# Twelve row buffers, second-layer weights read in place, and newly dealt attention slots in a transformer block on one core

## The chip, the cores and the metric

The kernel runs on one core of a Trainium2 chip (one program, one launch). The metric is the time of an execution on the device in microseconds (us). The engines are TensorE (PE, matmuls; PEld its weight loads), VectorE (DVE), ScalarE (ACT), GpSimd (POOL) and SyncE (SP), which only issues transfers here. Each has its own instruction stream; they meet at semaphores that the kernel writes out by hand.

## What is computed

A block of a transformer with modulation and a mixture of experts, for x of 16 batches, 256 positions, 128 features; 16 heads of 8; 8 experts with 512 hidden units, two for each position. From the reference:

```python
mod = (_silu(L0_c) @ L0_wmod).reshape(L0_c.shape[0], 6, 1, -1)
sa, ca, ga, sb, cb, gb = (mod[:, i] for i in range(6))
ga = (2 * (ga >= 0) - 1) * jnp.maximum(jnp.abs(ga), 0.25)   # gb alike
h = _layernorm(x, axis=-1) * (1 + ca) + sa
x = x + ga * _L0_attn_ref(h, ...)      # q, k, v, rope, causal softmax, Wo and bo
h = _layernorm(x, axis=-1) * (1 + cb) + sb
x = x + gb * _L0_ffn_ref(h, ...)       # top 2 of 8 experts, their shares normalised
# an expert: gelu_tanh(h @ w_fc[e] + b_fc[e]) @ w_proj[e] + b_proj[e]
```

## The kernel before

All 16 batches stay on the chip. The program has two parts that overlap at their seam.

**Attention, in steps of twelve slots.** `steps(emit)` walks t from -2 to 17, and each engine's `emit` walks the same twelve slots n (UNITS = 12). In step t PE multiplies queries by keys of batch t once to find each row's maximum (L1483 and what follows it, one unit per slot; DVE reduces it at L1228), and again, seven slots later, with the maxima taken off, for ACT's exponential (L822), POOL's causal cut (L695) and the product with the values (L1542). The same step runs the layer norm of batch t + 2 (`z`), the projections and the rotary turn of batch t + 1 (`turned_a`, `turned_b` on DVE, L1168; their sum `roped` on POOL, L703; its high part on ACT, and `low`, what remains of it, on DVE, L1175), and Wo, residual and second layer norm of batch t - 2. High and low parts of the queries and keys go into stacked operands by transfers that SP issues; the last of them follow `low`, and the next step's first matmul needs them.

**Which slot does what** is written out by hand: tables (`USES`, `PV_AT`, `HEADS_OUT_AT`, `SORT_AT`, `PAD_AT`) and comparisons `n == ...` in each `emit`. The small matmuls of a step share three PSUM banks (`misc`), dealt by `USES` and `BANK`. Pairs of batches are routed to experts in even steps (`routes()`: `find_top`, `find_at`, `find_gap`, `find_hot`, `choose` on DVE and what follows), and their rows written in expert order to DRAM by POOL's indirect transfers in odd steps (`sorts()`, L630).

**Residual.** DVE adds the bias bo to the Wo product, multiplies by the gate, and adds x (L1208, L1212, L1217); POOL copies the result to its place (L717).

**Experts, in row tiles of 128 rows.** Batches 0 to 11 make 55 tiles and 12 to 15 make 23; 78 in all, and the first 16 of them lie within the steps, from slot 8 of t = 16. For tile m: SP loads the rows into row buffer m modulo RING (`load_row`, RING = 6; the load of a buffer waits until the result of its previous tile has been sent), PE transposes them (L1405), ACT copies, PE runs four up matmuls (L1414), ACT four gelus (L785), PE four down matmuls (L1421), DVE weights the result (`weighted`, L987), POOL sends the rows to their places (`send`, L682, an indirect transfer). DVE also copies the expert's first-layer (`stage`, L978) and second-layer weights (L979) into one of three staging buffers, at an address that it reads as a number into a register (L977). PE's order in a tile is up of the next tile, transposition of the one after it, down of this one. The middle tiles run in loops over rounds of six tiles on each engine, the others are written out. POOL also sorts the rows of the last four batches between its sends, and ACT computes one exponential for the last pair's routing (L804).

**Finals.** Results come back batch by batch (`load_pairs`), DVE sums and gates (L996 and L1003), POOL adds x (L762), SP stores pairs of batches (L559).

## Time and profile before

| | us |
|---|---|
| runs | 678.11, 681.41, 683.73 (median 681.41) |
| the profiled execution, and its span | 683.58, 681.5 |
| PE busy, DVE, POOL, ACT (of the span) | 513.6 (75%), 433.8 (64%), 354.8 (52%), 307.6 (45%) |
| granted TensorE clock, mean | 0.904 of full |

Times in a trace count from the start of the span. A row of the timeline has start, duration, engine, source line, operation, output <- inputs, and in brackets the idle time before it and what ended it; an `x2` behind it joins repetitions. Times of one kind of instruction are in nanoseconds in the views by line. The chain of waits is the chain of work that ended last, in order of time.

### The profile page before, as it was taken

Reading aid. Unit: us, or ns where it says so; the run is one execution under the profiler, and the core shown is the slowest. Engines: PE = TensorE matmul, PEld = TensorE weight load, DVE = VectorE, ACT = ScalarE, POOL = GpSimd, SP = SyncE. Lnnn points to the kernel's source line nnn. Section 1 sums busy time; section 2 is a strip of 40 time slices with the busy share of each in tenths; the row PEclk is TensorE's granted clock in tenths of the full one; section 3 lists DMA queues with packets and bytes.
Section 4 is the critical chain, followed back from the end, with each engine's and each line's share of the span. In section 5 each row is a group of like instructions: output and inputs, shape, how many; then the busy total and the mean of one; then the engine's idle time right before and its main releaser. Section 6 shows DMA issues by size and latency. Waiting matters only on the chain.

```text
span 681.5 us, 13270 instructions
## 1 busy us (share of the span) xinstructions
PE 513.6 (75%) x3982; PEld 401.2 (59%) x3982; DVE 433.8 (64%) x1263; ACT 307.6 (45%) x865; POOL 354.8 (52%) x484
## 2 busy tenths in 40 slices
PE   0536888888779779779778877769778877799960
PEld 0424556556556557457556555459668766798850
DVE  3426787586795796797787787646544634446742
ACT  0003544344444444444443444447457555567740
POOL 8102344333862853854863855845843655535651
PEclk9958999698898798899989799869989999989995
DMA  3033134414324324425424523112211222215532
GB/s 106 18 87 110 54 74 113 117 58 143 106 85 129 107 79 135 110 67 143 139 75 104 136 72 85 53 33 56 62 52 44 64 65 62 60 33 151 153 108 91
DMA packets 70059, 60.32 MB, mean 89 GB/s; under 512 B 10297, under 2 KB 63165, under 8 KB 70000
## 3 DMA queue, kind: packets, MB, share of 16 engines
q1 hardware_dynamic: 63920, 49.55, 26.6%
q0 software_dynamic: 5056, 9.54, 4.2%
q10 hardware_dynamic: 1024, 0.53, 0.4%
q8 instruction: 28, 0.46, 0.3%
q14 instruction: 31, 0.25, 0.1%
HBM read 25.40 MB, written 13.03 MB: 56 GB/s over the span
## 4 chain that ended last, share of the span: by engine, by line
PE 32%; DVE 22%; issue 13%; POOL 10%; DMA 9%; ACT 5%; another core or an unknown queue 4%; SPq 4%; DVEq 1%; POOLq 0%; ACTq 0%
PE ps_sc L1414 6%; DVE maxima L1228 5%; PE ps_pv L1542 3%; PE ps_max L1421 3%; DMA q_stacks<-shift_t 3%; DVE z L971 3%; PE ps_pv L1421 2%; POOL sorted_rows L630 2%; POOL probs L695 2%; PE ps_sc L1515 2%; PE ps_sc L1511 2%; PE misc L1557 2%; ACT after_k L785 2%; DMA results<-after_k,row_in 2%
## 5 line engine op out<-in xcount | busy, mean ns | idle before, releaser
L822 ACT ACTIVATE probs<-ps_sc 128x512 f32<-128x512 f32 x192 | 114.4, 596 | 207.0 <-PE ps_sc L1511 116.6
L1228 DVE TENSOR_REDUCE maxima<-ps_max 128x2 f32<-128x512 f32 (+1 forms) x192 | 131.1, 684 | 95.7 <-PE ps_max L1492 53.1
L695 POOL TENSOR_SCALAR_AFFINE_SELECT probs<-probs 128x512 f32<-128x512 f32 x128 | 81.4, 641 | 83.5 <-ACT probs L822 82.8
L682 POOL DMA_INDIRECT results<-after_k,row_in x78 | 77.6, 995 | 83.3 <-DVE after_k L987 59.5
L1414 PE MATMUL ps_sc<-x_in,after_k 128*128 128x128 f32 x624 | 91.4, 292 | 27.6 <-ACT x_in L791 16.0
L1414 PEld LDWEIGHTS ps_sc<-x_in,after_k 128*128 128x128 f32 x624 | 80.6, 202 | 33.6 <-ACT x_in L791 19.0
L785 ACT ACTIVATE after_k<-ps_sc,after_k 128x128 f32<-128x128 f32 x312 | 98.7, 374 | 1.4 <-PE ps_sc L1414 0.7
L1542 PE MATMUL ps_pv<-probs,v_wides 128*32 128x256 f32 (+1 forms) x1024 | 62.5, 368 | 22.9 <-POOL probs L695 22.8
L630 POOL DMA_INDIRECT sorted_rows<-rows,slots x64 | 64.9, 1014 | 15.8 <-issue 11.3
L1511 PE MATMUL ps_sc<-q_stacks,k_diags 128*128 128x256 f32 x256 | 68.1, 350 | 3.2 <-DMA q_stacks<-shift_t 2.7
L978 DVE COPY after_k<-wfc_s 128x644 f32 x78 | 40.3, 516 | 31.4 <-issue 31.3
L791 ACT ACTIVATE x_in<-ps_max 128x128 f32<-128x128 f32 x78 | 21.7, 278 | 77.7 <-PE ps_max L1405 41.8
L1542 PEld LDWEIGHTS ps_pv<-probs,v_wides 128*32 128x32 f32 x1024 | 28.8, 118 | 47.4 <-POOL probs L695 27.2
L1490 PE MATMUL ps_max<-k_diags,q_stacks 128*128 128x512 f32 x128 | 56.0, 438 | 0.7 <-DVE maxima L1228 0.6
L1511 PEld LDWEIGHTS ps_sc<-q_stacks,k_diags 128*128 128x128 f32 x256 | 43.9, 210 | 5.5 <-DMA q_stacks<-shift_t 4.2
L1421 PE MATMUL ps_pv<-after_k 128*128 128x128 f32 x312 | 43.8, 285 | 3.6 <-ACT after_k L785 3.5
L1515 PE MATMUL ps_sc<-q_stacks,k_diags 128*128 128x128 f32 x256 | 46.4, 308 | 0.0
L1421 PE MATMUL ps_max<-after_k 128*128 128x128 f32 x312 | 43.8, 285 | 0.9 <-ACT after_k L785 0.8
L1524 PE MATMUL misc<-ident_s,shifts 128*128 128x128 f32 x128 | 27.9, 303 | 21.7 <-DVE shifts L1244 21.6
L733 POOL TENSOR_SCALAR var_eps<-moments 128x2 f32<-128x2 f32 x16 | 3.6, 224 | 75.9 <-DVE moments L962 75.9
L1515 PEld LDWEIGHTS ps_sc<-q_stacks,k_diags 128*128 128x128 f32 x256 | 37.8, 212 | 8.8 <-issue 8.6
L1421 PEld LDWEIGHTS ps_pv<-after_k 128*128 128x128 f32 x312 | 39.7, 199 | 5.0 <-ACT after_k L785 3.8
(160 smaller groups left out, 1016.1 us busy)
## 6 DMA issues: line engine op xcount, KB each, us to landing
k_diags<-k_stack SPq DMA_DIRECT2D x64, 128.0 KB
row_in<-sorted_rows SPq DMA_DIRECT2D x78, 65.0 KB
k_stack<-high SPq DMA_DIRECT2D x32, 128.0 KB
q_stacks<-high SPq DMA_DIRECT2D x32, 128.0 KB
gate_now<-gate_rows SPq DMA_DIRECT2D x16, 256.0 KB, 4.0
x_in<-in_x SPq DMA_DIRECT2D x16, 128.0 KB, 3.1
k_stack<-low SPq DMA_DIRECT2D x16, 128.0 KB
q_stacks<-low SPq DMA_DIRECT2D x16, 128.0 KB
```

The lines of the kernel that those rows point to most:

```text
L630: nc.gpsimd.indirect_dma_start(sorted_dram, bass.IndirectOffsetOnAxis(ap=slots[:, n, k:k + 1], axis=0), rows[:, FOUR * (p % 2) + n, :], No ...
L682: nc.gpsimd.indirect_dma_start(result_dram, bass.IndirectOffsetOnAxis(ap=row_in[u][:, D + 1:D + 2].bitcast(U32), axis=0), y_out[u], None, ...
L695: nc.gpsimd.affine_select(four, four, [[0, 4], [1, P]], ALU.is_ge, 0.0, base=0, channel_multiplier=-1).then_inc(S["causal_done"], 1)
L785: nc.scalar.activation(act[u % 2][:, hc, :], ps_sc[u % 2][:, hc * P:(hc + 1) * P], ACT.Gelu_apprx_tanh, bias=staged[u % 3][:, HID + hc:HID ...
L822: nc.scalar.activation(probs[:, g % 2, c], ps_sc[u % 2][:], ACT.Exp, scale=SCALE).then_inc(S["exp_done"], 1)
L1228: nc.vector.tensor_reduce(to, of, AX, ALU.max).then_inc(S["max_done"], 1)
L1414: last = nc.tensor.matmul(ps_sc[u % 2][:, hc * P:(hc + 1) * P], staged[u % 3][:, hc * P:(hc + 1) * P], row_t[u % 2], start=True, stop=True)
L1421: last = nc.tensor.matmul(ps_y[u % 2][:, 0:D], act[u % 2][:, hc, :], staged_proj[u % 3][:, hc, :], start=(hc == 0), stop=(hc == HC - 1))
L1490: nc.tensor.matmul(bank[:], q[:, g, P:T], ks[:, g, w:w + 2, :].rearrange("p w k -> p (w k)"), start=True, stop=False, skip_group_check=True)
L1511: last = nc.tensor.matmul(bank[:, n * T:(n + 1) * T], ks[:, g, 2 * c + n, 0:P], q[:, g, :], start=True, stop=True)
L1515: last = nc.tensor.matmul(bank[:, w * P:(w + 1) * P], ks[:, g, w, P:T], q[:, g, P:T], start=True, stop=True)
L1542: last = nc.tensor.matmul(ps_pv[ROWS * w:ROWS * (w + 1), a * P:T], vw[:, a, 4 * g + w, :], both[:, w, :] if a == 0 else later[:, w, :], st ...
```

## The change

- RING goes from 6 to 12 (row buffers and result buffers), and all loops over rounds are written out tile by tile.
- The second-layer weights are no longer copied: the down matmuls read `wproj_s` at an address that PE computes from the expert's number, which it loads itself. The first three tiles use one PSUM bank between tiles 0 and 1 (`y_bank`), so PE waits for DVE there.
- The attention slots are dealt anew. The gate is multiplied into Wo (`wo_gated`, on POOL in slot 8), the gate times the bias is added to x ahead of time (on POOL in slot 11), so the residual is one operation of DVE, written to its place.
- On DVE the routing operations move from slots 0 to 4 to slots 7 and 8, `turn_with` from 1 and 2 to 2 and 3, the normalisation of `z` from 3 to 5, `low` from 5 to 6, `divide` from slot 11 to slot 0 of the next step; on ACT the high part from 4 to 5 and the exponential of the routing from 5 to 8; on POOL `rope_sum` from 3 to 4.
- The last pair's routing exponential is a power on POOL instead of an exponential on ACT.
- Results are loaded per batch with a semaphore each, the last four batches' from the queues of SP and ACT, and the last four batches are stored one by one. The weights of Wo, its bias and the router are loaded at the start.

The core of the diff:

```diff
-RING = 6
+RING = 12
...
 USES = {
-    0: [('sh3', -1), ('qk', 1)],
-    1: [('rot', 1), ('attnT', -2)],
-    3: [('sh0', 0), ('wo', -2)],
-    5: [('zT', 2)],
-    6: [('sh1', 0)],
+    0: [('sh3', -1)],
+    1: [('attnT', -2), ('qk', 1)],
+    2: [('rot', 1)],
+    3: [('wo', -2), ('sh0', 0)],
+    6: [('sh1', 0), ('zT', 2)],
...
-PV_AT = {11: (0, 0), 2: (1, -1), 5: (2, -1), 8: (3, -1)}
+PV_AT = {0: (0, -1), 3: (1, -1), 6: (2, -1), 9: (3, -1)}
...
+        def y_bank(m):
+            return ps_y[0] if m < 2 else ps_y[m % 2]
...
+            def load_row(m):
+                at = sp.value_load(tile_at[:, m:m + 1], min_val=0, max_val=SORTED_TILES - 1)
+                if m >= RING:
+                    sent(sp, m - RING)
...
+                    if n == 8 and s.has(-1):
+                        nc.gpsimd.tensor_tensor(wo_gated[:], wo_s[:], gate_now[(s.t - 1) % 2][:, 0:D], ALU.mult).then_inc(S["wo_ready"], 1)
+                    if n == 11 and s.has(-1):
+                        nc.gpsimd.tensor_tensor(xr, xr, gate_now[(s.t - 1) % 2][:, 4 * D:5 * D].rearrange("p (o d) -> p o d", o=1).broadcast_to(wide),
+                                                ALU.add).then_inc(S["xres_ready"], 1)
...
-                        nc.gpsimd.tensor_copy(x1[:, s.t - 2], x1_now[:]).then_inc(S["x1_kept"], 1)
...
-                nc.vector.tensor_copy(staged_proj[u % 3].rearrange("p c d -> p (c d)"),
-                                      wproj_s[:, bass.ds(e, 1)].rearrange("p o c d -> p (o c d)")
...
-                    nc.vector.tensor_tensor(proj_b[:], misc[BANK["wo"]][:, 0:T].rearrange("p (a d) -> p a d", a=TILES),
-                                            bias, ALU.add).then_inc(S["wo_bias"], 1)
-                    nc.vector.tensor_tensor(proj_g[:], proj_b[:], gate, ALU.mult).then_inc(S["wo_gated"], 1)
-                    nc.vector.tensor_tensor(x1_now[:], proj_g[:], x_res[s.t % 2][:], ALU.add).then_inc(S["x1_done"], 1)
+                    s.wait(dve, S["xres_ready"], -2, 1, 1)
+                    nc.vector.tensor_tensor(x1[:, s.t - 2], misc[BANK["wo"]][:, 0:T].rearrange("p (a d) -> p a d", a=TILES),
+                                            x_res[s.t % 2][:], ALU.add).then_inc(S["x1_done"], 1)
...
+            def down(m):
+                e = pe.value_load(expert_of[:, m:m + 1], min_val=0, max_val=EXPERTS - 1)
+                pe.wait_ge(S["gelu_done"], (m + 1) * HC)
                 for hc in range(HC):
+                    last = nc.tensor.matmul(y_bank(m)[:, 0:D], act[m % 2][:, hc, :],
+                                            wproj_s[:, bass.ds(e, 1), hc, :].rearrange("p o d -> p (o d)"),
                                             start=(hc == 0), stop=(hc == HC - 1))
```

What the change makes of the order on DVE, from slot 3 of a routing step on. Before (`maxima` are the units of this step, `turned_b` the rotary turn, `top_at`, `gap`, `top_f`, `hot`, `chosen` the routing, `proj_b` to `x_now` the residual):

```order
L1168 SCALAR_TENSOR_TENSOR turned_b<-misc,bias_t,rope_t 128x256 x2
L1049 TENSOR_TENSOR gap<-top 128x4
L1051 CAST top_f<-top_at 128x8
L1228 TENSOR_REDUCE maxima<-ps_max 128x4
L1056 TENSOR_TENSOR hot<-route_s,top_f 128x64
L971 TENSOR_SCALAR z<-x_in,moments,rstd 128x128 x2
L1228 TENSOR_REDUCE maxima<-ps_max 128x2
...
L1228 TENSOR_REDUCE maxima<-ps_max 128x2
L1242 TENSOR_SCALAR shifts<-maxima 128x2x4
L1244 SCALAR_TENSOR_TENSOR shifts<-maxima,shifts 128x2x4
L1175 TENSOR_TENSOR low<-roped,high 128x512
L1228 TENSOR_REDUCE maxima<-ps_max 128x4
```

After, in the same place (the residual is `x<-misc,x_res`):

```order
L1208 TENSOR_REDUCE maxima<-ps_max 128x4
L1159 SCALAR_TENSOR_TENSOR turned_b<-misc,bias_t,rope_t 128x256 x2
L1208 TENSOR_REDUCE maxima<-ps_max 128x2
L1196 TENSOR_TENSOR x<-misc,x_res 128x256
L956 BN_STATS stats<-x 128x6 x2
L959 BN_AGGR moments<-stats 128x2 x2
L1208 TENSOR_REDUCE maxima<-ps_max 128x2
L1222 TENSOR_SCALAR shifts<-maxima 128x2x4
L1224 SCALAR_TENSOR_TENSOR shifts<-maxima,shifts 128x2x4
L968 TENSOR_SCALAR z<-x_in,moments,rstd 128x128 x2
L1208 TENSOR_REDUCE maxima<-ps_max 128x4
L1166 TENSOR_TENSOR low<-roped,high 128x512
```

Of the routing nothing stands ahead of `low` any more, two residual operations are gone, and `low` comes one slot later.

On PE, one tile of the expert phase. Before (`ps_sc` is the up product, `ps_max` with `row_in` the transposition, `ps_pv` the down product of the tile):

```order
L1409 REGISTER_ALU
L1414 MATMUL ps_sc<-x_in,after_k 128x128 x4
L1405 MATMUL ps_max<-ident_s,row_in 128x128
L1419 REGISTER_ALU
L1421 MATMUL ps_pv<-after_k 128x128 x4
```

After:

```order
L1381 MATMUL ps_sc<-x_in,after_k 128x128 x4
L1372 MATMUL ps_max<-ident_s,row_in 128x128
L1386 TENSOR_LOAD expert_of
L1386 ISA x2
L1389 ISA
L1389 MATMUL ps_pv<-wproj_s,after_k 128x128
L1389 ISA
L1389 MATMUL ps_pv<-wproj_s,after_k 128x128
L1389 ISA
```

PE now loads the expert's number behind the transposition and writes an address ahead of each down matmul, which are no longer one run of four.

On POOL, an attention step from `roped` on. Before:

```order
L703 TENSOR_TENSOR roped<-turned_a,turned_b 128x512
L695 AFFINE_SELECT probs<-probs 128x512
L713 TENSOR_SCALAR var_eps<-moments 128x2
L716 TENSOR_TENSOR rstd<-var_eps,half_s 128x2
L717 COPY x<-x_now 128x256
L695 AFFINE_SELECT probs<-probs 128x4x128
L695 AFFINE_SELECT probs<-probs 128x512
L721 TENSOR_TENSOR row_scaled<-z,gate_now 128x256
L728 TENSOR_TENSOR rows<-row_scaled,gate_now 128x2x128
```

After:

```order
L688 AFFINE_SELECT probs<-probs 128x512
L696 TENSOR_TENSOR roped<-turned_a,turned_b 128x512
L717 TENSOR_SCALAR var_eps<-moments 128x2
L720 TENSOR_TENSOR rstd<-var_eps,half_s 128x2
L688 AFFINE_SELECT probs<-probs 128x4x128
L688 AFFINE_SELECT probs<-probs 128x512
L724 TENSOR_TENSOR row_scaled<-z,gate_now 128x256
L731 TENSOR_TENSOR rows<-row_scaled,gate_now 128x2x128
L709 TENSOR_TENSOR wo_gated<-wo_s,gate_now 128x128
L688 AFFINE_SELECT probs<-probs 128x4x128
L688 AFFINE_SELECT probs<-probs 128x512
L713 TENSOR_TENSOR x_res<-x_res,gate_now 128x256
```

`roped` stands one slot later, the copy of `x` is gone, and two products with the gate stand behind the rows of the next layer.

## Rows read from the trace of the kernel before

**Rows 1.** Timeline, PE and DVE: first maxima matmul of steps, and `low`.

```profile
110.92 0.44 PE L1483 MATMUL ps_max<-k_diags,q_stacks 128*128 128x512 f32 x1
...
290.50 0.44 PE L1483 MATMUL ps_max<-k_diags,q_stacks 128*128 128x512 f32 x1
...
304.63 0.69 DVE L1175 TENSOR_TENSOR low<-roped,high 128x512 fp32r<-128x512 f32 x1
...
315.83 0.44 PE L1483 MATMUL ps_max<-k_diags,q_stacks 128*128 128x512 f32 x1
...
328.70 0.68 DVE L1175 TENSOR_TENSOR low<-roped,high 128x512 fp32r<-128x512 f32 x1
...
339.44 0.45 PE L1483 MATMUL ps_max<-k_diags,q_stacks 128*128 128x512 f32 x1
...
413.25 0.44 PE L1483 MATMUL ps_max<-k_diags,q_stacks 128*128 128x512 f32 x1
```

**Rows 2.** Busy time by window: window, length, PE, PEld, DVE, ACT, POOL, clock, DMA.

```profile
44.60:450.00 405.40, 327.00 (x2566) 228.98 (x2566) 302.46 (x885) 173.29 (x384) 219.37 (x326) 0.90 0.34 97
600.00:622.00 22.00, 21.97 (x178) 21.00 (x178) 12.25 (x31) 16.23 (x60) 9.73 (x10) 0.96 0.30 84
```

**Rows 3.** Timeline, DVE: `weighted` of tiles 0, 12, 51, 60 and 77.

```profile
458.24 0.35 DVE L987 SCALAR_TENSOR_TENSOR after_k<-ps_max,row_in,x_in 128x128 f32<-128x128 f32 x1 [6.38 <-PE ps_max L1421]
...
486.68 0.35 DVE L987 SCALAR_TENSOR_TENSOR after_k<-ps_max,row_in,x_in 128x128 f32<-128x128 f32 x1 [0.34 <-issue]
...
602.88 0.35 DVE L987 SCALAR_TENSOR_TENSOR after_k<-ps_pv,row_in,x_in 128x128 f32<-128x128 f32 x1 [1.25 <-PE ps_pv L1421]
...
621.38 0.35 DVE L987 SCALAR_TENSOR_TENSOR after_k<-ps_max,row_in,x_in 128x128 f32<-128x128 f32 x1 [0.50 <-PE ps_max L1421]
...
659.58 0.35 DVE L987 SCALAR_TENSOR_TENSOR after_k<-ps_pv,row_in,x_res 128x128 f32<-128x128 f32 x1 [0.61 <-PE ps_pv L1421]
```

**Rows 4.** Chain of waits, middle tiles: start, us, what.

```profile
513.98 1.28 ACT L804
...
526.62 3.90 DMA results<-after_k,row_in
```

**Rows 5.** Timeline, POOL: a send and the sorting transfer behind it.

```profile
548.08 0.97 POOL L682 DMA_INDIRECT results<-after_k,row_in  x1 [1.73 <-DVE after_k L987]
549.35 1.02 POOL L630 DMA_INDIRECT sorted_rows<-rows,slots  x1 [0.30 <-issue]
```

**Rows 6.** Views by line: count, min/median/max in ns, first and last start.

```profile
L977 DVEq FUSED_REGOPS  x102: 57/190/206, 447.8 to 654.2; - x102
L977 DVEq TENSOR_LOAD <-expert_of x78: 287/304/811, 447.2 to 653.9; - x78
...
L1419 PEldq FUSED_REGOPS  x6: 37/37/37, 555.7 to 632.7; - x6
...
L977 DVEq TENSOR_LOAD <-expert_of x1: 294/294/294, 571.2 to 571.2; - x1
...
L979 DVE COPY after_k<-wproj_s x1: 419/419/419, 571.2 to 571.2; 128x512 f32 x1
```

**Rows 7.** Timeline, DVE and POOL in t=10 and t=11.

```profile
298.74 1.40 DVE L1056 TENSOR_TENSOR hot<-route_s,top_f 128x64 f32<-128x64 f32 x1
...
322.73 2.42 DVE L971 TENSOR_SCALAR z<-x_in,moments,rstd 128x128 f32<-128x128 f32 x2
...
323.79 1.26 POOL L703 TENSOR_TENSOR roped<-turned_a,turned_b 128x512 f32<-128x512 f32 x1
...
326.11 0.43 DVE L1212 TENSOR_TENSOR proj_g<-proj_b,gate_now 128x256 f32<-128x256 f32 x1
...
329.90 0.67 DVE L971 TENSOR_SCALAR z<-x_now,moments,rstd 128x128 f32<-128x128 f32 x2
330.50 0.68 DVE L1228 TENSOR_REDUCE maxima<-ps_max 128x2 f32<-128x512 f32 x1
```

**Rows 8.** Timeline, DVE: the first final behind the last tile.

```profile
666.84 0.42 DVE L996 TENSOR_TENSOR after_k<-probs 128x256 f32<-128x256 f32 x1 [6.91 <-DMA probs<-results]
```

More of the change, by code:

```diff
@@ L598, in _ @@
+            for n in range(GROUP_PAIRS[0]):
+                store(PAIR * n, PAIR)
+            for m in range(ALL_ROW_TILES - RING, ALL_ROW_TILES):
+                sent(sp, m)
+            for b in range(GROUP_B[0], B, 2):
+                load_results(sp, b)
+            for b in range(GROUP_B[0], B):
+                store(b, 1)
+            sp.wait_ge(S["written"], 16 * (GROUP_PAIRS[0] + GROUP_B[1]))
         @block.gpsimd
@@ L762, in final @@
                 nc.gpsimd.tensor_tensor(x1[:, b], y_gated[b % 2], x1[:, b], ALU.add).then_inc(S["final_done"], 1)
-            for i in range(FIRST_ROUNDS + 1, ROUNDS):
-                for u in range(RING):
-                    send(i, u)
-                    if u % 3 != 2:
-                        final(4 * (i - FIRST_ROUNDS - 1) + 2 * (u // 3) + u % 3)
+            for m in range(TILES_IN - 1, ALL_ROW_TILES):
+                send(m)
+                sort_by_tile(m)
+                if m == CHOOSE_AT:
+                    pool.wait_ge(S["gap_done"], PAIRS)
+                    nc.gpsimd.tensor_tensor(gap_exp[:], euler[:], gap[:], ALU.pow).then_inc(S["gap_exp_done"], 1)
+                b = final_after(m)
+                if b is not None:
+                    final(b)
             for b in range(GROUP_B[0], B):
@@ L1016, in first_tile @@
                 dve.wait_ge(S["loaded_c"], 16 * (2 * EXPERTS + 2))
-                for u in range(3):
-                    stage(0, u)
+                for m in range(3):
+                    stage(m)
             last = Step(4 + PAIR * (PAIRS - 1))
@@ L1327, in emit @@
                     elif m >= 0:
-                        tile(*round_of(m))
+                        tile(m)
             steps(emit)
-            for n in range(TILES_IN, LONE * RING):
-                tile(*round_of(n))
+            for n in range(TILES_IN, ALL_ROW_TILES):
+                tile(n)
                 if n == TOP_AT:
@@ L1363, in _ @@
                             list_step(1, step)
-            dve.wait_ge(S["expert_done"], 2)
-            with dve.Fori(LONE, FIRST_ROUNDS + 1) as i:
-                for u in range(RING):
-                    tile(i, u)
-            for i in range(FIRST_ROUNDS + 1, ROUNDS):
-                for u in range(RING):
-                    tile(i, u)
-                    if u % 3 != 2:
-                        final(4 * (i - FIRST_ROUNDS - 1) + 2 * (u // 3) + u % 3)
+                b = final_after(n)
+                if b is not None:
+                    final(b)
             for b in range(GROUP_B[0], B):
@@ L1434, in tile @@
                     pe.wait_ge(S["y_done"], ALL_ROW_TILES - 2)
-                if isinstance(i, int) and i * RING + u == 1:
+                if m in (1, 2):
+                    pe.wait_ge(S["y_done"], m)
+                if m == 3:
                     pe.wait_ge(S["heads_done"], B * 4)
-                down(i, u)
+                down(m)
             def first_tile():
@@ L1625, in emit @@
                     elif m >= 0:
-                        tile(*round_of(m))
+                        tile(m)
             steps(emit)
-            for n in range(TILES_IN, LONE * RING):
-                tile(*round_of(n))
-                if n == RANK_AT:
+            for m in range(TILES_IN, ALL_ROW_TILES):
+                tile(m)
+                if m == RANK_AT:
                     rank(PAIRS - 1, misc[BANK["router"]])
-            with pe.Fori(LONE, ROUNDS - 1) as i:
-                for u in range(RING):
-                    tile(i, u)
-            for u in range(RING):
-                tile(ROUNDS - 1, u)
 def kernel(**inputs):
```

378 lines of the change are left out of this document (161 added, 217 removed), and 1 row of the table freed.

## The prediction

> **What bounds the kernel now.** I read the busy time by stretch first. Step t is one of the eighteen rounds of twelve slots; an attention step of the steady part starts with its first score matmul for maxima on PE (t=3, t=10, t=11, t=12 and t=15 are shown) [rows 1]. Twelve steps, t=3 to t=14, take 413.25 − 110.92 = 302.33 us, 25.19 each; the even step t=10 takes 25.33 and the odd t=11 takes 23.61. In the whole attention stretch PE is busy 327.00 of 405.40 us, DVE 302.46, POOL 219.37, at a granted TensorE clock of 0.90 of full (2.4 GHz) [rows 2]: nothing is full, so something serial sets the pace. The DVE timeline shows it. `low` (the last operand of the next batch's queries and keys) starts 304.63 − 290.50 = 14.13 us into t=10 and 328.70 − 315.83 = 12.87 us into t=11; the next step's first matmul follows 315.83 − 304.63 = 11.20 and 339.44 − 328.70 = 10.74 us later [rows 1], the time SP needs to issue the stacking transfers behind `low` and have them land. So a step is "DVE up to `low`" plus about 10.75 us of transfers.
>
> The row tiles come next. `weighted`, DVE's last operation on a tile, marks them: tile 0 at 458.24, tile 12 at 486.68, tile 51 at 602.88, tile 60 at 621.38, tile 77 at 659.58 [rows 3]. That is 28.44 us for the first 12 (2.37 each, beside the end of attention), 116.20 for the next 39 (2.98), 18.50 for nine (2.06), 38.20 for the last 17 (2.25). Around the nine at 2.06, PE is busy 21.97 of 22.00 us, at a clock of 0.96 [rows 2]. So 2.06 is PE's own price of a tile, and the slower tiles are held up by something else. The chain of waits names it: a result's way out takes 3.90 us after its issue, then a row load of the same buffer follows, and once ACT loads a table for 1.28 us [rows 4]. With six buffers a tile's load waits for the result of six tiles earlier; POOL sends results in one queue with the sorting of later rows, two such transfers 549.35 − 548.08 = 1.27 us apart [rows 5].
>
> **The change, part by part.** The sum starts from the profiled execution's 683.58 us (span 681.5 and 2.1 around it), 2.2 above the median 681.41.
>
> *Row buffers, 6 to 12.* A load now waits for the result of twelve tiles earlier: 12 × 2.06 = 24.7 us of cover instead of 12.4, and a turn of 15 us (six tiles of some 2.5) fits only in the first. POOL can be late by several us in the stretch where it sorts too. Tiles 12 to 50 go from 2.98 towards 2.06.
>
> *Second-layer weights in place.* DVE loses 78 copies, one a tile; the one shown takes 419 ns [rows 6]. That helps the last 17 tiles, where DVE's copies stand beside the finals: from 2.25 to 2.06. For it PE must read the expert's number itself. DVE does this today: 304 ns for the register load and 190 for the register operation behind it; PE's own register operation takes 37 ns [rows 6]. Per tile on PE: 0.30 + 0.19 + four address writes of 0.04 = 0.65 us. PE's queue holds matmuls ahead of it: the load stands behind four up matmuls and a transposition, about half of the tile's 2.06 us, so 0.65 is covered if the sequencer runs ahead of the array. On DVE it does: at 571.2 a register load starts beside the start of an earlier tile's copy [rows 6]. I take 0 exposed; bounds 0 and 0.65 a tile.
>
> *Expert sum.* 12 × 2.3 = 27.6, 65 × 2.06 = 133.9, 1.4 for tiles 1 and 2, which share one PSUM bank and wait for DVE, 1.0 for POOL's lag at the change of group: 163.9, against 659.58 − 458.24 = 201.34. **−37.4.** The ACT table load of 1.28 us and its return, gone because POOL makes the last exponential, are in it.
>
> *Attention slots.* Ahead of `low` in an odd step: two of the three residual operations go (0.43 each) and one more maximum of 0.68 comes (`low` is one slot later) [rows 7]: 12.87 − 0.86 + 0.68 = 12.69, and 10.74 behind it give 23.43. In an even step the routing operations go behind `low` too; counting `hot` alone, 1.40 [rows 7], 14.13 − 0.86 + 0.68 − 1.40 = 12.55, and with 10.75 it is 23.3. Behind `low` they stand in slots that wait for transfers, and cost nothing as long as they fit there: five maxima (3.4), `hot`, and the small ones beside them leave several of the 10.75 us. PE, with 327.00 us over sixteen batches, 20.4 each at today's clock, is near but not the bound. So 23.5 for all: 12 × (23.5 − 25.19) = **−20.3**; the first four steps, where `low` moves back a slot and nothing else is gained, +0.8 each: **+3.2**. Bounds: 22.0 − 25.19 in all twelve, −38.3 (case D below), and 0.
>
> *Gate and bias folded.* POOL loses a copy and gets a product over 128x128 and one over 128x256 columns, a quarter and a half of `roped`, whose 128x512 takes 1.26 [rows 7]: 0.32 + 0.63. POOL is busy 219.37 of 405.40 us [rows 2], so it is hidden; what it can do is hold DVE. Where `roped` runs on POOL, `z`, begun 1.06 earlier, lasts 2.42 us for the pair against 0.67 elsewhere [rows 7]. The Trainium skill, SBUF — State Buffer, section "SBUF: two separate sides", says that VectorE and GpSimd take their shared port pair as an exclusive lock for a whole instruction; the trace agrees with the 2.42. By that rule alone the two new POOL operations could add up to 0.95 us to each of twelve steps, +11.4, and the moved `roped` could free as much. I take 0: they stand behind `low`, in the slots with slack.
>
> *Start and end.* One more DVE operation and a wider gate table at the start, +0.4; the first sorted rows arrive a little later on POOL's queue in t=15 and t=16, +0.6. After tile 77 the first final waits 6.91 us for its loads [rows 8]; those go now over two queues and per batch, the last stores too: **−2.3**, between 0 and −4. The unrolled loops I put at 0.
>
> Sum: 683.6 − 20.3 + 3.2 − 37.4 + 1.0 − 2.3 = 627.8; less the 2.2 by which the profiled run stands above its median: **626**.
>
> **The rivals.** *A, PE pays for the register reads.* If the sequencer doesn't run ahead, 0.65 us × 65 = +42.3, 668; half exposed, 647. For it: each down matmul has its own address write in front. Against: the DVE row. *B, slower:* the register load waits until the array is empty, and each tile pays drain and refill on top of it. From 627.8 to 683.6 are 55.8 us, 0.72 a tile over 77 tiles: that decides. At 1.1 us a tile (0.65 and another 0.45 for the refill, a guess between 0 and one tile's second half) it is +85, 711. Nothing in the trace shows a PE register load. *C, attention gains nothing:* the waits return behind `low`, because routing and the folded products, with the lock above, make DVE late in slots 7 to 11; the step stays at 25.2: 626 + 20 = 646. For it: PE idles in routing steps and `hot` was stalled beside POOL. *D, attention gains more:* the odd step loses `z`'s stall (2.42 − 0.67 = 1.75, to 21.7), the even one the small routing operations ahead of `low`, which I put at 1.0 together (to 22.3): 22.0 for all, 626 − 18 = 608. *The change doesn't do what it says:* the ring was not the limit and POOL's queue is: tiles 12 to 50 hold 39 sends and 18 sorts and pads, 57 × 1.27 = 72.4 us, against 80.3 for 39 × 2.06. POOL is not the bound, by that, though close; if it is, about 10 us are lost, 636, inside my forecast's own range.
>
> **How the numbers follow.** Forecast 0.55 (own range 613 to 640), C 0.16, D 0.12, A 0.09 (half of it, 0.04, still faster by over 1%, which is about what this kernel's measurement can tell from no change; 0.05 within it), B 0.08. Range 604 to 658: it takes in C, D and A half exposed, and leaves out B, A in full and 0.05 beyond D, 0.18. Faster by over 1%: 0.55 + 0.16 + 0.12 + 0.04 = 0.87; within 1%: 0.05; slower: 0.08.
>
> **What would show it.** The start of each step's first maxima matmul: 23.5 apart where I am right, 25.2 for C, 22 for D; `low` under 13 us into every step, and the next start 10.7 behind it. `weighted` every 2.06 us from tile 13 to 77, with PE busy all the time; A and B show as gaps on PE between the transposition and the first down matmul of every tile, and as PE's sequencer in the chain of waits. Row loads no longer follow a result's way out in the chain. DVE's `hot` at 0.2 to 0.4 us. The prediction is wrong if steps don't shorten where `low` comes earlier, if PE's own price of a tile grows, or if POOL's queue sets the middle tiles.

## The result and the profile after

The changed kernel takes 664.22 us (median of ten, 657.17 to 670.67) against 683.24 for the kernel before, a ratio of 0.970 (95% interval 0.965 to 0.976): faster by 3.0%, 19 us, where 56 were forecast and 604 to 658 given. Its profiled execution has a span of 661.5 us, 20.0 less than before. By stretch, from the timelines of both (predicted terms from the sum, put on the same stretches):

| stretch | before | after | predicted | measured |
|---|---|---|---|---|
| start to the first maxima matmul of t=3 | 110.92 | 114.80 | +3.6 | +3.9 |
| t=3 to t=15, twelve steps | 302.33 | 289.50 | −20.3 | −12.8 |
| t=15 to tile 0 weighted | 44.99 | 47.30 | +0.6 | +2.3 |
| tiles 0 to 12 | 28.44 | 32.02 | +0.6 | +3.6 |
| tiles 12 to 51 | 116.20 | 105.56 | −34.9 | −10.6 |
| tiles 51 to 77 | 56.70 | 50.83 | −3.1 | −5.9 |
| behind tile 77 | 21.92 | 21.49 | −2.3 | −0.4 |

Two thirds of what is missing, 24 of 36 us, lies in tiles 12 to 51. `weighted` of tiles 0, 12, 51, 60 and 77, the rows that answer to [rows 3]:

```profile
451.60 0.35 DVE L982 SCALAR_TENSOR_TENSOR after_k<-ps_max,row_in,x_in 128x128 f32<-128x128 f32 x1 [7.25 <-PE ps_max L1389]
...
483.62 0.35 DVE L982 SCALAR_TENSOR_TENSOR after_k<-ps_max,row_in,x_in 128x128 f32<-128x128 f32 x1 [1.93 <-PE ps_max L1389]
...
589.18 0.35 DVE L982 SCALAR_TENSOR_TENSOR after_k<-ps_pv,row_in,x_in 128x128 f32<-128x128 f32 x1 [1.32 <-PE ps_pv L1389]
...
606.59 0.35 DVE L982 SCALAR_TENSOR_TENSOR after_k<-ps_max,row_in,x_in 128x128 f32<-128x128 f32 x1 [0.80 <-issue]
...
640.01 0.35 DVE L982 SCALAR_TENSOR_TENSOR after_k<-ps_pv,row_in,x_res 128x128 f32<-128x128 f32 x1
```

Busy time by window (window, length, PE, PEld, DVE, ACT, POOL, clock, DMA share, GB/s), for the attention stretch, tiles 12 to 51, and the late tiles:

```profile
45.10:450.00 404.90, 325.91 (x2587) 228.26 (x2588) 279.03 (x854) 175.39 (x397) 229.04 (x342) 0.91 0.36 101
483.62:589.18 105.56, 86.23 (x675) 79.69 (x675) 37.74 (x118) 62.43 (x236) 61.63 (x67) 0.97 0.24 60
...
590.00:640.00 50.00, 49.40 (x422) 47.55 (x420) 31.08 (x73) 39.48 (x149) 33.62 (x37) 1.00 0.48 138
```

The late tiles came out as forecast or better, 50.83 / 26 = 1.96 us each with PE busy all the time. In the middle a tile still takes 2.71 and PE is idle 19 of 105.56 us, with twelve buffers. Ring and load are not late there: the load of tile 35 is issued at 515.7, here in the view by line (count, min/median/max in ns, first and last start), and its transposition runs at 533.35.

```profile
L554 SPq DMA_DIRECT2D row_in<-sorted_rows x1: 338/338/338, 515.7 to 515.7; - x1
```

Nor were they late before: with six buffers, in tiles 12 to 51 of the kernel before, PE waited for a row load once, 0.5 us (a view of waits: us in total, times, longest).

```profile
PE ps_max L1405 <- DMA row_in<-sorted_rows: 0.5, 1, 0.5
```

What is late shows in the timeline. POOL issues four indirect transfers with little or no pause; PE transposes tile 15 at 484.48 and runs tile 13's down product behind it, done by 485.7; but ACT copies the transposition 3.5 us after it, and DVE weights tile 13 2.5 us after it, both within 0.1 us of each other, and both about 0.7 us after POOL has issued the last transfer (`remote` is an event that the profile doesn't place):

```profile
482.21 0.96 POOL L625 DMA_INDIRECT sorted_rows<-rows,slots  x1 [0.30 <-issue]
483.47 0.98 POOL L675 DMA_INDIRECT results<-after_k,row_in  x1 [0.30 <-issue]
484.75 0.99 POOL L675 DMA_INDIRECT results<-after_k,row_in  x1 [0.30 <-issue]
...
486.35 0.99 POOL L625 DMA_INDIRECT sorted_rows<-rows,slots  x1 [0.28 <-issue]
...
484.48 0.27 PE L1372 MATMUL ps_max<-ident_s,row_in 128*128 128x128 f32 x1
...
488.02 0.28 ACT L791 ACTIVATE x_in<-ps_max 128x128 f32<-128x128 f32 x1 [3.98 <-remote]
...
488.12 0.35 DVE L982 SCALAR_TENSOR_TENSOR after_k<-ps_pv,row_in,x_in 128x128 f32<-128x128 f32 x1 [3.21 <-remote]
```

I call this a late signal: ACT's copy over 0.7 us behind the end of the transposition. After tile 8 there are 15 of them in the changed kernel and 12 in the kernel before, all at tiles 11 to 51, where POOL sorts and pads between its sends, and none behind. The waits of DVE in tiles 12 to 51 (us in total, times, longest) come to 50 us before the weighting:

```profile
DVE after_k L982 <- PE ps_max L1389: 21.5, 15, 3.5
DVE after_k L982 <- remote: 17.0, 6, 3.2
...
DVE after_k L982 <- PE ps_pv L1389: 11.2, 8, 3.7
```

In the attention steps, first maxima matmuls and `low`, which answer to [rows 1] (t=3, t=8, `low` of t=8, t=9, `low` of t=9, t=15):

```profile
114.80 0.47 PE L1452 MATMUL ps_max<-k_diags,q_stacks 128*128 128x512 f32 x1 [1.97 <-DMA k_diags<-k_stack]
...
234.19 0.47 PE L1452 MATMUL ps_max<-k_diags,q_stacks 128*128 128x512 f32 x1 [2.06 <-DMA k_diags<-k_stack]
...
248.06 0.68 DVE L1166 TENSOR_TENSOR low<-roped,high 128x512 fp32r<-128x512 f32 x1
...
258.05 0.46 PE L1452 MATMUL ps_max<-k_diags,q_stacks 128*128 128x512 f32 x1 [0.96 <-DMA k_diags<-k_stack]
...
270.44 0.89 DVE L1166 TENSOR_TENSOR low<-roped,high 128x512 fp32r<-128x512 f32 x1
...
404.30 0.47 PE L1452 MATMUL ps_max<-k_diags,q_stacks 128*128 128x512 f32 x1 [0.91 <-DMA k_diags<-k_stack]
```

A step of the changed kernel is "DVE up to `low`" plus the transfers: 13.87 + 9.99 in t=8, and 12.39 for `low` of t=9. In the kernel before it was not: no step from t=3 to t=14 began with a wait of PE for these transfers. PE lost its time inside the steps, most of all to POOL's `probs` and DVE's `shifts`; only since the change does it wait for the transfers (waits of PE in t=3 to t=14, the first two before, the last one after):

```profile
PE ps_pv L1542 <- POOL probs L695: 18.2, 14, 2.3
PE misc L1524 <- DVE shifts L1244: 17.4, 16, 1.9
...
PE ps_max L1452 <- DMA k_diags<-k_stack: 21.5, 13, 2.1
```

Odd steps came out as worked out (`low` after 12.39 us for 12.69); the even ones are 1.3 us over their 12.55. In t=8 PE runs the first microseconds at the lower of its two levels (1.2 GHz), in t=9 it doesn't (windows of six us from the start of t=8 and of t=9; the clock is the number behind POOL's count):

```profile
234.00:240.00 6.00, 5.81 (x36) 3.94 (x37) 3.06 (x11) 1.59 (x4) 1.79 (x4) 0.72 0.54 180
258.00:264.00 6.00, 5.80 (x44) 4.23 (x44) 4.42 (x17) 2.15 (x6) 2.07 (x6) 1.00 0.52 168
```

The difference goes with the clock, not with the step being even. Run e10 (below) leaves the attention steps as they are, and its trace has even steps of both kinds: t=6 begins at full clock and has `low` after 195.00 − 182.43 = 12.57 us, t=8 begins at 0.74 and has it after 242.16 − 228.38 = 13.78.

```profile
182.43:188.43 6.00, 5.99 (x44) 4.21 (x44) 4.47 (x15) 2.55 (x7) 3.41 (x5) 1.00 0.56 175
228.38:234.38 6.00, 6.00 (x37) 3.94 (x38) 3.35 (x11) 1.79 (x5) 1.87 (x4) 0.74 0.51 176
...
195.00 0.67 DVE L1171 TENSOR_TENSOR low<-roped,high 128x512 fp32r<-128x512 f32 x1
...
242.16 0.67 DVE L1171 TENSOR_TENSOR low<-roped,high 128x512 fp32r<-128x512 f32 x1
```

The thirteen traces with these attention slots agree: in the even steps t=4 to t=12 `low` comes after 12.57 us where the first six run at full clock (median of 27), after 13.86 where they run at 0.72 to 0.74 (25), after 15.2 at about 0.5 (13); in odd steps after 12.39, 13.56 and 15.04. A wait of PE of 2 us stands ahead of both kinds (t=13 here waits 2.00 us and begins at full clock), so the wait alone does not decide the clock; no run shows what does, and none set the clock by itself. PE was not at the lower level for longer than before: about 34 us of these twelve steps against 61, where it fell in the middle of steps (both worked out from windows of one us).

What DVE saved, it now waits for PE. Groups of DVE in t=3 to t=14 (busy, mean ns, idle ahead): `hot` was 1201 ns in these steps before and is 219, `z` of the input 982 and is 430, but the four-column maxima wait 32.3 us for PE where they waited 13.6. Two other routing operations grew where `hot` shrank (`top_f` from 165 to 468 ns, `gap_den` from 318 to 665).

```profile
L1208 DVE TENSOR_REDUCE maxima<-ps_max 128x4 f32<-128x512 f32 x48 | 32.9, 685 | 32.3 <-PE ps_max L1454 32.3
...
L968 DVE TENSOR_SCALAR z<-x_in,moments,rstd 128x128 f32<-128x128 f32 x22 | 8.5, 430 | 0.0
L1047 DVE TENSOR_TENSOR hot<-route_s,top_f 128x64 f32<-128x64 f32 x6 | 1.3, 219 | 0.0
```

PE's register reads cost what was put down for them, and are covered (view by line; ns):

```profile
L1386 PEldq TENSOR_LOAD <-expert_of x78: 296/302/943, 446.2 to 637.5; - x78
L1386 PEldq FUSED_REGOPS  x78: 151/151/165, 446.7 to 637.8; - x78
```

### The profile page after: what moved, and what is told of

Its sections match the earlier page's. It is cut to its first block, busy times and chain, and to the rows that moved or that the text cites. A ratio compares the mean times of both kernels' runs of the same rounds, so it can differ in the third digit from the quotient of the medians.

```text
span 661.5 us, 13283 instructions
## 1 busy us (share of the span) xinstructions
PE 504.8 (76%) x3982; PEld 392.6 (59%) x3982; DVE 383.1 (58%) x1153; ACT 301.6 (46%) x862; POOL 365.3 (55%) x502
## 4 chain that ended last, share of the span: by engine, by line
PE 39%; SPq 16%; DVE 13%; DMA 9%; issue 7%; ACT 5%; POOL 5%; another core or an unknown queue 3%; DVEq 0%; POOLq 0%; ACTq 0%
PE ps_sc L1381 8%; DMA k_diags<-k_stack 7%; PE ps_max L1389 5%; SPq L503 5%; PE misc L1555 5%; SPq L515 5%; SPq L495 4%; PE ps_pv L1511 4%; PE ps_pv L1389 3%; DVE maxima L1208 3%; ACT after_k L785 3%; PE ps_max L1452 2%; SPq L504 2%; DVE z L968 2%
## 5 line engine op out<-in xcount | busy, mean ns | idle before, releaser
L1208 DVE TENSOR_REDUCE maxima<-ps_max 128x2 f32<-128x512 f32 (+1 forms) x192 | 131.0, 684 | 108.3 <-PE ps_max L1454 55.6
L688 POOL TENSOR_SCALAR_AFFINE_SELECT probs<-probs 128x512 f32<-128x512 f32 x128 | 83.3, 656 | 55.2 <-ACT probs L819 54.0
L1381 PE MATMUL ps_sc<-x_in,after_k 128*128 128x128 f32 x624 | 88.1, 286 | 21.1 <-ACT x_in L791 10.7
L1381 PEld LDWEIGHTS ps_sc<-x_in,after_k 128*128 128x128 f32 x624 | 79.0, 199 | 25.1 <-ACT x_in L791 19.4
L1452 PE MATMUL ps_max<-k_diags,q_stacks 128*128 128x512 f32 x64 | 31.4, 491 | 38.6 <-DMA k_diags<-k_stack 37.9
L1459 PE MATMUL ps_max<-k_diags,q_stacks 128*128 128x512 f32 x128 | 53.4, 417 | 0.2 <-DVE maxima L1208 0.2
L1389 PE MATMUL ps_max<-wproj_s,after_k 128*128 x320 | 48.1, 296 | 2.5 <-ACT after_k L785 1.3
L1389 PEld LDWEIGHTS ps_max<-wproj_s,after_k 128*128 128x128 f32 x320 | 41.1, 201 | 7.7 <-issue 5.7
L1484 PE MATMUL ps_sc<-q_stacks,k_diags 128*128 128x128 f32 x256 | 44.0, 296 | 0.3 <-ACT probs L819 0.3
L1480 PEld LDWEIGHTS ps_sc<-q_stacks,k_diags 128*128 128x128 f32 x256 | 43.5, 208 | 0.9
L1389 PE MATMUL ps_pv<-wproj_s,after_k 128*128 x304 | 41.1, 278 | 1.0 <-issue 0.6
L1389 PEld LDWEIGHTS ps_pv<-wproj_s,after_k 128*128 128x128 f32 x304 | 36.9, 191 | 2.5 <-issue 1.9
```

Source lines behind the costliest of these rows:

```text
L688: nc.gpsimd.affine_select(four, four, [[0, 4], [1, P]], ALU.is_ge, 0.0, base=0, channel_multiplier=-1).then_inc(S["causal_done"], 1)
L1208: nc.vector.tensor_reduce(to, of, AX, ALU.max).then_inc(S["max_done"], 1)
L1381: last = nc.tensor.matmul(ps_sc[m % 2][:, hc * P:(hc + 1) * P], staged[m % 3][:, hc * P:(hc + 1) * P], row_t[m % 2], start=True, stop=True)
L1389: last = nc.tensor.matmul(y_bank(m)[:, 0:D], act[m % 2][:, hc, :], wproj_s[:, bass.ds(e, 1), hc, :].rearrange("p o d -> p (o d)"), start=( ...
L1452: nc.tensor.matmul(bank[:].rearrange("p (w k) -> p w k", w=4), q[:, g, 0:P], ks[:, g, :, 0:P], start=True, stop=False, skip_group_check=True)
L1459: nc.tensor.matmul(bank[:], q[:, g, P:T], ks[:, g, w:w + 2, :].rearrange("p w k -> p (w k)"), start=True, stop=False, skip_group_check=True)
```

## The experiments

Three theories on tiles 12 to 51. **R**, as predicted: with six buffers the loads waited for results, and the rest is small. **S-each**: every indirect transfer that POOL issues beside the tiles, beyond a tile's own send, costs the tiles over a microsecond. **S-run**: what costs is two or more indirect transfers issued back to back, because PE's signals to ACT and DVE come late then. All edits are on the changed kernel; "us slower" is by medians against its 664.2, and the ratios are to the kernel before in the same round, with 95% intervals (the changed kernel: 0.970, 0.965 to 0.976). The two disagree by up to 10 us (e14, e16), so a difference of a few us is read from a stretch of the profile. Tiles 12 to 51 take 104.5 to 108.6 us in the twelve profiles that leave them as in the changed kernel, its own 105.6 among them; tiles 51 to 77 take 50.5 to 51.5 where nothing is edited in or beside them.

**e1, six buffers again.**

```diff
-RING = 12
+RING = 6
...
-                if n >= 0 and rest == 0:
+                if 0 <= n < GROUP_PAIRS[0] and rest == 0:
```

> The changed kernel with six row buffers instead of twelve, all else kept. Theory R (as predicted: with six buffers the loads waited for results): the middle tiles 12 to 51 go from 105.6 us back towards the 116 of before, so 8 to 12 us slower than the changed kernel, about 672 to 676. Theory S (the middle tiles are held by something that POOL's sorting transfers bring with them, whatever the ring; in the changed kernel a row load is issued some 17 us before its transposition and still the tile stalls): within 3 us of the changed kernel, 661 to 667.

672.5 us, 0.987 (0.982 to 0.993): 8 slower, where R wanted 8 to 12 and S less than 3. The number is R's, the place is not: tiles 12 to 51 take 108.4 us, 2.9 more, which is within the spread of runs that leave them alone, and tiles 51 to 77 take 56.9, 6.1 more. There results are loaded behind the rows, and the edit moves these loads six tiles forward too, as their place is counted from RING; which of the two costs the 6.1 is not shown. So the ring is worth at most some 4 us by these profiles (108.4 against the lowest 104.5) in the stretch for which 35 had been counted.

**e2, sixteen sorting transfers more, where none belong.**

```diff
+                if 53 <= m < 69:
...
+                    nc.gpsimd.indirect_dma_start(
+                        spare_dram[k % 4], bass.IndirectOffsetOnAxis(ap=slots[:, k % FOUR, 0:1], axis=0),
+                        rows[:, FOUR + k % FOUR, :], None).then_inc(spare_done[k % 4], 16)
```

> The changed kernel, and POOL issues one more sorting transfer (128 rows of 520 bytes to a spare tensor in DRAM) behind each of the sends of tiles 53 to 68, where no sorting takes place and a tile takes 1.96 us. Theory S: a sorting transfer beside the tiles costs 1.2 to 1.4 us each, as in tiles 28 to 51 (67.1 us for 23 tiles with 16 such transfers, 45.1 at 1.96), so 16 of them cost 15 to 22 us, with gaps of 2 to 4 us between transposition and ACT's copy of it. Theory R, and every theory in which POOL has room enough (1.27 x 2 = 2.5 us a tile is more than 1.96, and the twelve buffers take up the lag): 16 x 0.6 = 9 us at most, by POOL's own pace, and no gaps ahead of ACT's copy.

682.5 us, 1.005 (0.999 to 1.010): 18 slower, all that the change had won, 1.1 us for each transfer. Tiles 51 to 77 take 72.7 us instead of 50.8, with late signals up to 5.3 us, as of tile 59:

```profile
600.78 0.27 PE L1383 MATMUL ps_max<-ident_s,row_in 128*128 128x128 f32 x1
...
606.34 0.28 ACT L802 ACTIVATE x_in<-ps_max 128x128 f32<-128x128 f32 x1 [5.55 <-remote]
```

In the changed kernel ACT's copy of every tile from 54 on comes within 0.04 us of the end of the transposition. What the middle tiles suffer can be made where there was none of it; with e1, R falls.

**e3 and e5, the same rows in plain transfers,** from SP's queue (13, ahead of tiles 53 to 65) and from POOL's (16):

```diff
+                if m >= 65:
+                    sp.dma_start(spare_dram[m - 65], rows[:, FOUR + m % FOUR, :]).then_inc(spare_done, 16)
```

> The changed kernel, and SP issues one more plain transfer (the same 128 rows of 520 bytes, to a spare tensor) behind each of the last 13 row loads, which it issues while tiles 53 to 65 run. If any transfer to DRAM beside the tiles delays them, some 13 x 1.3 = 17 us slower; if only POOL's indirect transfers do, within 2 us of the changed kernel.

> The changed kernel, and POOL issues one more plain transfer (128 rows of 520 bytes, no row numbers, to a spare tensor) behind the sends of tiles 53 to 68: e2 with a plain transfer in place of the sorting one. Theory S1 (what stalls the tiles is any transfer from POOL's queue right behind another): like e2, 15 to 20 us slower than the changed kernel, some 682. Theory S2 (it takes the row numbers, an indirect transfer): below 3 us slower, 664 to 667.

e3: 664.1 us, 0.972 (0.941 to 1.002), nothing. e5: 658.8 and 674.2 in two runs, no interval; its profile has a span of 656.9 and no late signal in tiles 53 to 77, which take 2.6 us more together. Bytes that leave beside the tiles don't hold them back as e2's transfers do.

**e6, POOL busy without a transfer** (one copy of 128x320 behind each of the same sends):

> The changed kernel, and POOL makes one more copy of 128x320 within the core behind the sends of tiles 53 to 68, about as long as the issue of an indirect transfer (0.97 us). Theory S1 and S2 (the transfer is what stalls): below 3 us slower. Theory S3 (POOL being busy without a pause is enough, by its own pace or by its memory port): 10 to 18 us slower, with gaps of 2 to 4 us ahead of ACT's copy as in e2.

660.7 us, 0.965 (0.958 to 0.972): not slower, and no late signal in these tiles, which take 1.6 us more together. The copies took 0.46 us each, half of what was meant, so POOL kept a pause in each tile; the run excludes less than it should have.

**e12, e2 with 16 rows instead of 128.**

```diff
-                        spare_dram[k % 4], bass.IndirectOffsetOnAxis(ap=slots[:, k % FOUR, 0:1], axis=0),
-                        rows[:, FOUR + k % FOUR, :], None)
+                        spare_dram[k % 4], bass.IndirectOffsetOnAxis(ap=slots[0:16, k % FOUR, 0:1], axis=0),
+                        rows[0:16, FOUR + k % FOUR, :], None)
```

> e2 with sorting transfers of 16 rows instead of 128 behind each of the sends of tiles 53 to 68 (8.3 KB instead of 66.6). If what holds the tiles is POOL's issue of an indirect transfer, whatever its size: as in e2, some 15 to 18 us slower than the changed kernel, 679 to 683. If it is the rows that move (their descriptors and bytes): an eighth, 2 to 3 us slower, 665 to 668.

688.4 us, 1.009 (1.004 to 1.014): 24 slower. In tiles 51 to 77 it is 18.2 us, against 21.9 in e2: an eighth of the rows costs nearly as much, so it is in the main not the rows that move, but that POOL issues.

**e9 and e13, eight sorts behind every third send, and the same with pauses.**

> The changed kernel with eight extra sorting transfers to a spare tensor, one behind every third send of tiles 53 to 74 (e2 had sixteen, one behind each). Theory S-each (every sorting transfer costs its 1.1 us): 8 x 1.1 = 9 us slower than the changed kernel. Theory S-run (what holds the tiles is a run of three and more indirect transfers with no pause on POOL between them; the trace shows every late signal inside or just behind such a run): three transfers in a row here, then a pause, so below 4 us slower.

> e9 (eight extra sorting transfers, behind every third send of tiles 53 to 74), and POOL makes a copy of 128x800 within the core ahead of and behind each of them, so that about 1 us or more passes between one indirect transfer and the next. Theory S-run (only indirect transfers back to back hold PE's signals): within 4 us of the changed kernel, 662 to 668, though POOL has more to do than in e9. Theory S-each (every indirect transfer beyond one a tile costs its 1.1 to 1.9 us, however it is spaced): as e9, 676 to 681.

e9: 679.0 us, 0.994 (0.989 to 0.998), 15 slower: each sort costs 1.9 us, though of three sends one stands alone. The three in a row (send, sort, send) that the expectation had put below 4 us cost that much; S-run as I had put it missed. e13, with a copy of 128x800 on POOL ahead of and behind each: 679.7 us, 1.004 (0.997 to 1.010). By its time S-each would stand, but its trace says something else: DVE waits for `remote` 2.5 us once in tiles 51 to 77, where e9 has 11.1 us in six:

```profile
DVE after_k L1001 <- remote: 2.5, 1, 2.5
```

```profile
DVE after_k L993 <- remote: 11.1, 6, 2.3
```

The late signals are all but gone (one of 0.8 us is left in these tiles), and in their place the copies on POOL stretch DVE's copies of the weights (590 to 650 us, mean 914 ns in e13, then 557 in e9), for which PE now waits 9.0 us, and 5.9 in e9:

```profile
L994 DVE COPY after_k<-wfc_s 128x644 f32 x23 | 21.0, 914 | 4.7 <-issue 4.5
```

```profile
L986 DVE COPY after_k<-wfc_s 128x644 f32 x23 | 12.8, 557 | 8.2 <-issue 8.1
```

The Trainium skill, SBUF — State Buffer, section "SBUF: two separate sides", says that the shared port pair is an exclusive lock, which the VectorE or GpSimd instruction that starts first holds for the whole instruction; the trace agrees, 914 against 557 ns. So e13 changed two things at once, and left open what a transfer costs that stands alone.

**e15 and e16, no transfer more, only in groups.** POOL holds back the sends of tiles 53 to 76 and issues them in threes, or in twos:

```diff
-                send(m)
+                if not 53 <= m < 77:
+                    send(m)
+                elif (m - 53) % 3 == 2:
+                    pool.wait_ge(S["y_done"], m + 1)
+                    for back in range(2, -1, -1):
+                        send(m - back)
```

> The changed kernel with no transfer more: POOL holds back the sends of tiles 53 to 76 and issues them in threes, one right behind the other, once the third tile is weighted (eight groups; a result leaves at most two tiles, 4 us, later, and the twelve buffers give 24 us). Theory S-run (three indirect transfers back to back hold PE's signals): late signals at every group and 1 to 2 us each, 8 to 16 us slower than the changed kernel, 672 to 680. Theory S-each (only transfers beyond one a tile cost): within 3 us, 661 to 667.

> The same in twos (twelve groups). S-run, if three in a row are needed: within 3 us of the changed kernel. If two in a row are enough: 1 us each, 12 us slower. S-each: within 3 us.

Threes: 675.3 us, 0.992 (0.988 to 0.995), 11 slower. In its profile tiles 53 to 77 take 56.0 us instead of 47.2, 1.1 for each of the eight groups. The trace shows a group and `weighted` of five tiles: 3.48 us from the first to the second, over the group, 1.95 for each of the next two, and 3.46 over the next group.

```profile
614.61 0.99 POOL L675 DMA_INDIRECT results<-after_k,row_in  x1 [0.45 <-issue]
615.91 0.97 POOL L675 DMA_INDIRECT results<-after_k,row_in  x1 [0.30 <-issue]
617.18 0.97 POOL L675 DMA_INDIRECT results<-after_k,row_in  x1 [0.30 <-issue]
...
615.45 0.34 DVE L987 SCALAR_TENSOR_TENSOR after_k<-ps_max,row_in,x_res 128x128 f32<-128x128 f32 x1
618.93 0.35 DVE L987 SCALAR_TENSOR_TENSOR after_k<-ps_pv,row_in,x_in 128x128 f32<-128x128 f32 x1 [2.32 <-remote]
620.88 0.34 DVE L987 SCALAR_TENSOR_TENSOR after_k<-ps_max,row_in,x_in 128x128 f32<-128x128 f32 x1
622.83 0.35 DVE L987 SCALAR_TENSOR_TENSOR after_k<-ps_pv,row_in,x_res 128x128 f32<-128x128 f32 x1
626.29 0.35 DVE L987 SCALAR_TENSOR_TENSOR after_k<-ps_max,row_in,x_in 128x128 f32<-128x128 f32 x1 [2.19 <-remote]
```

Twos: 669.5 us, 0.991 (0.986 to 0.997); in its profile tiles 51 to 77 take 55.6 us, 4.8 more, 0.4 for each group, with no copy of ACT later than 0.9 us; the rest of its ratio lies outside the tiles that were edited, and two in a row cost less than three. No work was added and no byte moved more. S-each, which foresaw nothing, falls as the whole account, and S-run stands: indirect transfers issued back to back hold the tiles. That a transfer by itself costs nothing is not shown (e13).

**e10, the pads taken off POOL's queue.** SP reads each expert's first free row and writes 128 blank rows there in a plain transfer:

```diff
-PAD_BY_TILE = {27: 0, 28: 1, 40: 2, 41: 3, 43: 4, 44: 5, 46: 6, 47: 7}
+PAD_BY_TILE = {}
+PADS_FROM = 45
...
+                if m == PADS_FROM:
+                    sp.wait_ge(S["pads_ready"], 2)
+                    for e in range(EXPERTS):
+                        at = sp.value_load(pad_slots[0:1, 1, e:e + 1], min_val=0, max_val=(SORTED_TILES - 1) * P)
+                        sp.dma_start(sorted_dram[bass.ds(at, P), :], blank_s[:].bitcast(F32)).then_inc(S["padded_b"], 16)
```

> The changed kernel with the eight padding transfers of the last four batches taken off POOL's queue: SP reads each expert's first free row into a register and issues a plain transfer of 128 rows there, at its row load 45; the sorts stay where they are. Theory S: tiles 39 to 51 lose most of their stalls, 5 to 11 us faster than the changed kernel, 653 to 659. Theory R: nothing changes (within 2 us).

652.1 us, 0.959 (0.950 to 0.969): 12 faster than the changed kernel by the medians, with intervals that just touch. Tiles 12 to 51 take 95.6 us instead of 105.6, well below the spread, and the late signals at tiles 11 to 51 go from 15 to 6 (10 to 15 in the runs that leave these tiles alone). Eight transfers fewer on POOL's queue gave 10 us there, where six buffers more gave at most 4.

**e4, the copy of the second-layer weights back on DVE, no register load on PE:**

> The changed kernel with DVE's copy of the second-layer weights back and no register load on PE. As predicted (PE's register reads are covered, DVE's copy only mattered in the last tiles): tiles 51 to 77 go from 50.8 us back to about 54 to 56, 3 to 6 us slower in all. Rival A (PE pays for the register reads): faster by up to 0.65 us a tile in tiles 12 to 51, up to 25 us.

670.1 us, 0.989 (0.971 to 1.006): 6 slower by the medians, not clear of the interval. By its profile 2.4 us of it lie in tiles 51 to 77, 53.2 us against 50.8; the 108.9 in tiles 12 to 51 are at the edge of the spread. Rival A would have made it faster.

**e7 and e8, two steps of the attention slots undone or carried on.** Routing back in slots 0 to 5; and `low` in slot 5:

```diff
-                    if n == 6 and s.has(1):
+                    if n == 5 and s.has(1):
                         low_part()
```

> The changed kernel with DVE's routing operations back in slots 0 to 4 and the routing exponential back in slot 5, the rest of the new slots kept. As predicted (a step is DVE up to `low` plus the transfers): `low` of the six even steps comes 2.0 to 2.8 us later and these steps last as much longer, 12 to 17 us in all, about 676 to 681. Rival (the even steps end by something else): within 3 us, and `low` of an even step late without a longer step.

> The changed kernel with `low` in slot 5, ahead of the normalisation of `z` and of the maxima of slot 6. As predicted (a step is DVE up to `low` plus 10.9 us of transfers): `low` comes 0.7 to 1.4 us earlier into a step and the steps shorten from 24.1 to 22.8 to 23.4, so 8 to 16 us faster than the changed kernel, 648 to 656. Rival (`low` already waits for POOL's sum or ACT's high part, or something else ends the step): within 3 us of it.

e7: 667.3 us, 0.975 (0.967 to 0.983), 3 slower, which the intervals don't tell from nothing. From `low` of t=2 to `low` of t=14 it takes 395.69 − 105.01 = 290.68 us, the changed kernel 393.00 − 103.93 = 289.07; runs that leave the steps alone take 284.5 to 295.2, so 12 us are excluded and a few would not show. At like clocks `low` of an even step does come later: after 14.60 and 14.63 us in t=10 and t=12 of e7, where the clock is 0.72 and 13.86 is usual, and after 13.87 in t=6, at full clock, for 12.57. The move was worth some 0.7 to 1.3 us in an even step, not the 2.0 to 2.8 expected. e8: 657.9 us, 6 faster by the medians, no interval. Its steps begin earlier and shorten little (timeline, first matmul of t=3 and of t=15):

```profile
109.78 0.45 PE L1452 MATMUL ps_max<-k_diags,q_stacks 128*128 128x512 f32 x1
...
396.90 0.46 PE L1452 MATMUL ps_max<-k_diags,q_stacks 128*128 128x512 f32 x1 [0.23 <-DMA k_diags<-k_stack]
```

287.12 us for the twelve against 289.50, where runs that leave the steps alone take 284.3 to 295.6: no gain that can be told. t=3 starts 5.0 us sooner, and 2.7 sooner than in any of those runs (112.5 to 115.8); but with the same edit it starts at 111.7 in e14 and 112.9 in e11, so what `low` in slot 5 wins in the first steps stays unclear. The rule behind this expectation did not hold: PE no longer waits for the transfers at the heads of these steps, as in the kernel before, and something inside the step sets its length.

**e11 and e14, versions that are faster than both.** e10 with `low` in slot 5, and with the sorts spread to every second or third tile (e11) or at their old tiles (e14):

> e10, and the sixteen sorts of the last four batches spread to every second or third tile (6 to 20 and 29 to 45), and `low` in slot 5 as in e8. Theory S-run: the runs on POOL break up, tiles 12 to 51 come to 2.1 to 2.4 us each, 82 to 92 us instead of 105.6, and with e8's 5 to 7 us the kernel comes to 638 to 650. Theory S-each: 16 x 1.1 us of sorts stay, 648 to 656.

> e10 and e8 together, with the sorts at their old tiles: pads from SP, `low` in slot 5. If the two gains lie in different stretches and add up (11.6 and 5.5 us): 645 to 649. If the stalls only move (an earlier seam between attention and tiles meets later rows): 651 to 656.

e11: 649.5 us, 0.952 (0.941 to 0.963); e14: 647.3 us, 0.960 (0.951 to 0.969). The two are alike within their intervals, 15 and 17 us better than the changed kernel by the medians, some 12 and 7 by the ratios; 10 us of it are e10's (tiles 12 to 51 take 95.3 us in e14). Spreading the sorts gave nothing: these tiles take 97.5 us in e11, where S-run had wanted 82 to 92. In its trace a sort still stands in a row of three with the sends around it.

## Why the prediction missed

- **What holds the middle tiles: wrong, and the step that failed.** "With six buffers a tile's load waits for the result of six tiles earlier ... Tiles 12 to 50 go from 2.98 towards 2.06." The chain did name the results' way out, and I took the first explanation that it gave; the waits of PE spoke against it, with 0.5 us for row loads in all these tiles. Measured: −10.6 us instead of −34.9, and at most some 4 of it by the ring (e1). What the runs show in its place is POOL's transfers back to back, which let PE's signals arrive late (e2, e12, e15, and e10, which takes eight of them away for 10 us). The late signals stood in the trace of before, eight of the twelve as ACT's waits for a `remote` event behind a finished transposition. What gave the 10.6 was not isolated.
- **The rival that names POOL's queue** came nearest, for another reason and too small: "about 10 us" for 24. It priced POOL's own pace, 57 × 1.27 = 72.4 us against 80.3, over the whole stretch. The trace has 61 transfers there, and in tiles 28 to 49 there are 37 for 21 tiles, 47.0 us by that pace against 43.3 at 2.06; and e15 is slower without one transfer more.
- **Second-layer weights in place: right.** 302 + 151 ns and four address writes of 46 were covered; the copy was worth 2.4 us in the last tiles (e4). Rivals A and B didn't occur. PE's price of a tile was even 1.96, not 2.06, at a clock of 1.00 instead of 0.96.
- **Attention: −12.8 instead of −20.3.** The 10.7 us behind `low` were read as the transfers' time; in the kernel before PE did not wait for them, and that the changed kernel needs 10.8 from `low` to the next step is in part luck. In the changed kernel the rule holds, with one term missed, the clock at the head of a step: even steps at full clock have `low` after 12.57 us, as good as the 12.55 put down, but in the profiled run they begin at 0.73 or less and need 13.8 to 14.4. Over six even steps that is 8.4 us, more than all that is missing. 24.13 a step instead of 23.5. (The rounds are twenty, not eighteen; nothing hangs on it.)
- **`low` one slot later in the first steps:** t=3 came 3.9 us later where 3.6 were put down; 1.6 to 4.9 in other runs with the same slots.
- **Gate and bias folded:** nothing seen, as put down, though no run undid it. The two operations take 454 and 725 ns on POOL (0.32 and 0.63 were worked out), and DVE's maxima stay at 684 ns.
- **Tiles 0 to 12 and the way to tile 0** cost 3.0 and 1.7 us more than put down; no run isolated why.
- **The end:** the first final still waits 7.08 us for its loads, 6.91 before [rows 8]; only 0.4 of 2.3 us came.

## What to carry to other kernels

When the chain says that a transfer's way out comes last, look at how long the engine that uses the buffer waits for its load (0.5 us here), before counting on more buffers. Count a software-issued queue over its densest stretch, and look at whether its transfers come back to back; a transfer that another queue can issue plainly belongs there (e10). Where a step of one kernel takes two lengths, compare the granted clock at its head first: 1.3 us went with it here.
